# Feed-forward stages: moments of both token groups ahead of the first group's normalisation, second group normalised one tile per step, its features split one step sooner

## What was changed

The statistics (`bn_stats`, `bn_aggr`) of both groups and GpSimd's two operations on them are issued at the head of the stage, ahead of the first group's normalisation on VectorE; their buffers hold both groups. The second group's four tiles are normalised one a step, in steps 1 to 4, in place of two a step in steps 2 and 3. The high and low parts of its features are taken in steps 5 and 6, in place of 6 and 7. The transposes stay at the end of step 5 of TensorE's order. `ff8`, with one group, computes what it did in the same order.

```diff
@@ -1005,10 +1005,10 @@
     NG = tiles // GT
     N = GT * P
     with Scope(nc, name) as s:
-        stats = s.sb("stats", [P, GT, 6])
-        mv = s.sb("mv", [P, GT, 2])
-        vare = s.sb("vare", [P, GT])
-        rstd = s.sb("rstd", [P, GT])
+        stats = s.sb("stats", [P, NG, GT, 6])
+        mv = s.sb("mv", [P, NG, GT, 2])
+        vare = s.sb("vare", [P, NG, GT])
+        rstd = s.sb("rstd", [P, NG, GT])
         xn = s.sb("xn", [P, GT, D])
         XT = [[s.sb(f"XT{i}{p}", [P, DC, N], F32R) for p in "hl"] for i in range(2)]
         sil = [s.sb(f"sil{i}", [P, N]) for i in range(2)]
@@ -1149,17 +1149,17 @@
                     silu(g, f)
                     if g or f:
                         high(*divmod(g * FC + f - 1, FC))
-                    if g + 1 < NG and f in (6, 7):
-                        x_high(g + 1, f - 6)
+                    if g + 1 < NG and f in (5, 6):
+                        x_high(g + 1, f - 5)
             high(NG - 1, FC - 1)
 
         @block.gpsimd
         def _(pool):
             def inverse_std(g):
                 pool.wait_ge(mv_done, GT * (g + 1))
-                nc.gpsimd.tensor_scalar(vare[:, :], mv[:, :, 1], LN_EPS, None, ALU.add).then_inc(vare_done, 1)
+                nc.gpsimd.tensor_scalar(vare[:, g, :], mv[:, g, :, 1], LN_EPS, None, ALU.add).then_inc(vare_done, 1)
                 pool.wait_ge(vare_done, g + 1)
-                nc.gpsimd.tensor_tensor(rstd[:, :], vare[:, :], consts["minus_half"][:, 0:GT],
+                nc.gpsimd.tensor_tensor(rstd[:, g, :], vare[:, g, :], consts["minus_half"][:, 0:GT],
                                         ALU.pow).then_inc(rstd_done, 1)
 
             def accumulate(g, f):
@@ -1179,7 +1179,8 @@
                 nc.gpsimd.tensor_tensor(inv[:, :], msq[:, :], consts["minus_half"][:, 0:GT],
                                         ALU.pow).then_inc(inv_done, 1)
 
-            inverse_std(0)
+            for g in range(NG):
+                inverse_std(g)
             if convert is not None:
                 for dst, src in convert[:POOL_PART]:
                     nc.gpsimd.tensor_copy(dst, src).then_inc(pool_conv, 1)
@@ -1187,27 +1188,25 @@
                 for f in range(FC):
                     if rms and (g or f) and g * FC + f <= NG * FC:
                         accumulate(*divmod(g * FC + f - 1, FC))
-                    if g + 1 < NG and f == 1:
-                        inverse_std(g + 1)
                     if rms and g >= 1 and f == 3:
                         inverse_rms(g - 1)
 
         @block.vector
         def _(dve):
             def stat(g, j):
-                nc.vector.bn_stats(stats[:, j, :], X[:, g * GT + j, :]).then_inc(stat_done, 1)
+                nc.vector.bn_stats(stats[:, g, j, :], X[:, g * GT + j, :]).then_inc(stat_done, 1)
 
             def moments(g):
                 dve.wait_ge(stat_done, GT * (g + 1))
                 for j in range(GT):
-                    nc.vector.bn_aggr(mv[:, j, :], stats[:, j, :]).then_inc(mv_done, 1)
+                    nc.vector.bn_aggr(mv[:, g, j, :], stats[:, g, j, :]).then_inc(mv_done, 1)
 
             def normalise(g, tiles):
                 dve.wait_ge(rstd_done, g + 1)
                 if g >= 1:
                     dve.wait_ge(xt_done, DC * g)
                 for j in tiles:
-                    nc.vector.tensor_scalar(xn[:, j, :], X[:, g * GT + j, :], mv[:, j, 0:1], rstd[:, j:j + 1],
+                    nc.vector.tensor_scalar(xn[:, j, :], X[:, g * GT + j, :], mv[:, g, j, 0:1], rstd[:, g, j:j + 1],
                                             ALU.subtract, ALU.mult).then_inc(xn_done, 1)
 
             def x_low(g, c):
@@ -1254,6 +1253,10 @@
             for j in range(GT):
                 stat(0, j)
             moments(0)
+            for g in range(1, NG):
+                for j in range(GT):
+                    stat(g, j)
+                moments(g)
             normalise(0, range(GT))
             x_low(0, 0)
             x_low(0, 1)
@@ -1264,15 +1267,10 @@
                     if (g or f) and g * FC + f <= NG * FC:
                         low(*divmod(g * FC + f - 1, FC))
                     if g + 1 < NG:
-                        if f in (0, 1):
-                            stat(g + 1, 2 * f)
-                            stat(g + 1, 2 * f + 1)
-                        if f == 1:
-                            moments(g + 1)
-                        if f in (2, 3):
-                            normalise(g + 1, (2 * f - 4, 2 * f - 3))
-                        if f in (6, 7):
-                            x_low(g + 1, f - 6)
+                        if 1 <= f <= GT:
+                            normalise(g + 1, (f - 1,))
+                        if f in (5, 6):
+                            x_low(g + 1, f - 5)
                     if rms and g >= 1 and f == 3:
                         mean_square(g - 1)
                     add = scaled_add if rms else plain_add
```

## What the kernel has to compute

```python
def _layernorm(x, axis=-1, eps=1e-05):
    m = jnp.mean(x, axis=axis, keepdims=True)
    v = jnp.var(x, axis=axis, keepdims=True)
    return (x - m) / jnp.sqrt(v + eps)
...
        # _L0_ffn_ref: weights made ternary beforehand
        gu = jnp.einsum('bsd,hd->bsh', x, wq_gu)
        gate, up = jnp.split(gu, 2, axis=-1)
        h = jax.nn.silu(gate) * up
        hn = rms_norm(h)
        wq_p = ternary_quant(w_proj)
        return jnp.einsum('bsh,dh->bsd', hn, wq_p)
...
    x = x + _L0_attn_a_ref(_layernorm(x, axis=-1), ...)
    x = x + _L0_ffn_ref(_layernorm(x, axis=-1), ...)
    x = x + _L0_attn_b_ref(_layernorm(x, axis=-1), ...)
    x = x + _L0_ffn_ref(_layernorm(x, axis=-1), ...)
    x = x + _L1_attn_a_ref(_layernorm(x, axis=-1), ...)
    x = x + _L1_ffn_ref(_layernorm(x, axis=-1), ...)
    x = x + _L1_attn_b_ref(_layernorm(x, axis=-1), ...)
    x = x + _L1_ffn_ref(_layernorm(x, axis=-1), ...)
```

## The kernel as it stood

| | us |
|---|---|
| median of 3 runs | 1626.25 |
| the runs | 1626.25, 1699.28, 1625.98 |
| profiled execution, its own time | 1617.72 |
| span of its slowest core | 1615.9 |
| spans of the cores | 1608.3 to 1615.9 |
| PE busy (matmuls) | 1455.0 (90%) |
| DVE busy | 1048.4 (65%) |
| ACT busy | 851.6 (53%) |
| POOL busy | 352.7 (22%) |

### Its profile

How to read it: one execution, slowest core, us unless ns; L and a number is a source line. 1 busy time by engine, 2 the same in 40 slices (tenths; PEclk the granted TensorE clock), 3 DMA queues, 4 the chain that set the end, 5 groups by cost and what they waited for, 6 DMA issues and landing times. The chain is left out here.

```text
span 1615.9 us, 29728 instructions; the slowest of 8 cores (1608.3 to 1615.9 us)
## 1 busy us (share of the span) xinstructions
PE 1455.0 (90%) x11715; PEld 1026.3 (64%) x11715; DVE 1048.4 (65%) x2008; ACT 851.6 (53%) x1607; POOL 352.7 (22%) x396
## 2 busy tenths in 40 slices
PE   5999999999998877778877898998989998999998
PEld 4999999999996744547531222222222677899996
DVE  4777777777665444455479888888880434765662
ACT  3777776777766410015231677766776221444442
POOL 3223233233233411204440000000000001233320
PEclk9999999999999985579985899999998999999999
DMA  3101101100000010000521000000000002222200
GB/s 104 40 8 34 40 7 34 40 8 27 1 1 1 1 46 3 3 8 1 158 66 58 2 26 26 27 26 25 4 2 1 7 1 79 80 88 88 86 27 8
DMA packets 23995, 52.15 MB, mean 32 GB/s; under 512 B 9001, under 2 KB 11561, under 8 KB 21298
## 3 DMA queue, kind: packets, MB, share of 16 engines
q1 hardware_dynamic: 23858, 50.26, 9.8%
HBM read 47.81 MB, written 2.23 MB: 31 GB/s over the span
## 5 line engine op out<-in xcount | busy, mean ns | idle before, releaser
L2019 DVE TENSOR_REDUCE ga5m_nm<-ga5m_M 128x1 f32<-128x1024 f32 x256 | 303.1, 1218 | 46.0 <-PE ga5m_M L1877 45.8
L1976 ACT ACTIVATE ga5m_pr<-ga5m_E 128x1024 f32<-128x1024 f32 x341 | 262.3, 812 | 124.6 <-PE ga5m_E L1904 124.5
L1877 PE MATMUL ga5m_M<-ga_K,ga_Q 48*128 48x512 bf16 x512 | 183.8, 420 | 20.1 <-DVE ga5m_nm L2019 17.8
L1904 PE MATMUL ga5m_E<-ga_Q,ga_K 51*128 51x512 bf16 x512 | 174.4, 400 | 22.0 <-ACT ga5m_pr L1976 22.0
L1943 PE MATMUL ga5m_O<-ga5m_pr,ga_Vx 128*32 128x256 f32 x2048 | 165.7, 410 | 0.7 <-DVE ga_AO L2035 0.5
L288 POOL TENSOR_TENSOR all_X<-all_X,at_part 128x512 f32<-128x512 f32 x64 | 82.5, 1288 | 260.3 <-ACT at_part L475 260.3
L1904 PEld LDWEIGHTS ga5m_E<-ga_Q,ga_K 51*128 51x128 bf16 x512 | 36.1, 94 | 148.0 <-ACT ga5m_pr L1976 86.2
L602 DVE CUSTOM_DVE_ANT_0 at_S<-at_S,at_cap 128x128 f32<-128x128 f32 (+7 forms) x128 | 97.3, 760 | 19.2 <-PE at_S L333 19.2
L1943 PEld LDWEIGHTS ga5m_O<-ga5m_pr,ga_Vx 128*32 128x32 f32 x2048 | 45.2, 111 | 82.0 <-issue 51.1
L483 ACT ACTIVATE at_prob<-at_S,at_nmin 128x128 f32<-128x128 f32 (+7 forms) x128 | 94.8, 741 | 1.7 <-DVE at_nmin L602 1.7
L1225 DVE TENSOR_TENSOR ff_hf<-ff_sil,ff_up 128x512 f32<-128x512 f32 (+1 forms) x56 | 36.2, 646 | 87.0 <-ACT ff_sil L1125 87.0
(11 more groups left out here) (478 smaller groups left out, 4222.7 us busy)
## 6 DMA issues: line engine op xcount, KB each, us to landing
at_raw<-in_pack SPq DMA_DIRECT2D x8, 1027.0 KB, 6.1
at_slope<-in_slopes SPq DMA_DIRECT2D x16, 512.0 KB, 4.7
at_raw_qk<-in_qk SPq DMA_DIRECT2D x16, 256.0 KB, 5.2
at_raw_vo<-in_vo SPq DMA_DIRECT2D x16, 256.0 KB, 5.0
ga_Q<-ga_qs SPq DMA_DIRECT2D x16, 192.0 KB
ga_Q<-ga5m_mpart SPq DMA_DIRECT2D x192, 1.0 KB, 1.7
at_traw<-in_gu SPq DMA_DIRECT2D x8, 256.0 KB, 3.0
s_wug<-in_ug SPq DMA_DIRECT2D x1, 2048.0 KB, 15.6
```

The source lines that it names most:

```text
L1877: mm = nc.tensor.matmul(Mb[i % 2][:, x * 512:(x + 1) * 512], Q[n % SLOTS][0:FULL, qh, slot, q0:q0 + P], K[n % SLOTS][0:FULL, x * 512:(x + ...
L1904: mm = nc.tensor.matmul(Eb[:, e % 3, :], K[n % SLOTS][rows, kt * P:(kt + 1) * P], Q[n % SLOTS][rows, qh, j % 2 * 2 + j // 2, :], start=Tru ...
L1976: nc.scalar.activation(pr[:, a % NR:a % NR + b - a, :].rearrange("p a n -> p (a n)"), Eb[:, a % 3:a % 3 + b - a, :].rearrange("p a n -> p ...
L2019: nc.vector.tensor_reduce(nm[h % 2][:, r:r + 1], Mb[i % 2][:, :], AX.X, ALU.max, negate=True).then_inc(m_read, 1)
```

## Measured

New time over old: 0.9903, so faster.

The changed kernel takes 1608.29 us (median of 4 runs) where the kernel before took 1626.25 us. The ratio of its runs to those of before is 0.9903, interval 0.9876 to 0.993: about 16 us, 11 to 20, are gone. The forecast was 1618.5 us, with a range of 1611 to 1628.

The account below looks back on a forecast made before the run. TensorE was taken to bound the feed-forward stages. Wait between groups -6.4, normalisations -4 and heads +2.7 summed to -7.7 us from 1626.25, forecasting 1618.5 us, with 1611 to 1628 eight times in ten.

Parts of the forecast that it names:

- Wait between the groups: TensorE's wait for the second group's low features: 1.9 us saved in ff2 and ff4 each, all 2.6 in ff6, together 6.4.
- Normalisations beside GpSimd's additions: In ff2 and ff4, one tile a step leaves 1.7 us of waits for 2.2 plus slow-clock matmuls: about 4 us saved.
- Each normalisation stands behind one addition: Second group on VectorE: two normalisations took 2.80 us beside two GpSimd additions of 2.71, so each seems behind one.
- The heads pay 2.7 us: At three stage heads, second-group moments cost 0.4 us and GpSimd's second pair beside the first normalisation perhaps 0.5: 2.7 us lost.
- The collision with GpSimd's power: At the stage heads, in the strongest rival: heads lose 1.5 us each behind GpSimd's power; no separate chance given.
- The strongest rival to the forecast: TensorE waits 1 us a step in two stages, heads lose 1.5 us each, ending at 1631 us; no chance given.

## Review

### Why the kernel became faster, and why by twice the forecast

**The measured outcome and its main cause.** The three feed-forward stages of eight tiles lost 14.3 us of 213.5, and the kernel 1 per cent. The main cause is that the features of the second group are split one step sooner: alone, that takes 9.9 us off the stages (ratio of the kernel 0.9936, interval 0.9893 to 0.9979). It shortens TensorE's wait between the two groups from 3.1 to 1.1 us in `ff2` and `ff4` and removes 2.6 us in `ff6`, 6.6 us together, and with the wait goes the stretch at half clock behind it (3.4 us on most cores). The moments at the head with one tile a step take 6.0 us alone and 3.8 on top of it.

**The sum forecast 7.7 us less; the stages gave 14.3.** Term by term:

- *Wait between the groups, 6.4 us.* The main step that failed. The wait was priced by its length alone, and the half clock behind it was put at nothing. The waits themselves held: 6.6 us by the traces. But this part of the change alone gave 9.9 us, as each of `ff2` and `ff4` also lost the stretch at half clock behind the wait, some 1.5 us. With the kernel of before left in its order and its waits mostly filled with dummy matmuls, no core fell to half clock behind those of `ff2`, the granted clock of one core there rose from 0.91 to 1.00, and `ff2` and `ff4` took 3.1 us less each for two such stretches. The slow matmuls stood in the timeline of before (427 ns apart in place of 233), right behind both waits, and should have been counted: eight of them at 0.2 us are 1.5 us a stretch.
- *Normalisations beside GpSimd's additions, 4 us, by waits of 1.7 us a stage in place of 2.2 "and some slow-clock matmuls".* Near in size: with the whole order at the old addresses the waits fell by 0.2 us a stage (0.19 + 1.79 in place of 2.17), and the stretch behind them, 1.5 us a stage, went, about 3.5 us in all. In the changed kernel itself the waits did not fall at all: 0.25 + 2.39 us against 2.17. That the sum came out close is partly luck, as the reason given for the old wait was wrong (next point).
- *Each normalisation stands behind one addition.* Right for the tiles that start during an addition (1.40 and 1.50 us against 0.40 for one that meets none). The Trainium skill, in "SBUF — State Buffer", section "Who interferes with whom", says that VectorE and GpSimd share a pair of ports as an exclusive lock, and that issue order decides who blocks; the trace agrees (the low part, with two inputs in SBUF, took 1.63 us in place of 0.68 beside an addition). But why the old pair took 2.80 us was misread: what counted was not two tiles in a step but two additions in a row, piled up by GpSimd's work on the moments. With the moments alone moved, two tiles a step took 1.71 us, and TensorE's waits of the first group were 1.26 us, less than with one tile a step (1.98).
- *The heads pay 2.7 us.* Wrong, and the second largest part of the miss: from the first statistics to the first gate matmul `ff4` and `ff6` took 0.11 us more each, `ff2` 0.46 us less, as its four normalisations no longer meet GpSimd's casts (1.35 us in place of 1.94). Together 0.24 us gained, 2.9 us off the forecast. The collision with GpSimd's power that was feared did not show.
- *Not in the forecast: the addresses.* The larger moment buffers shift the rest by 128 bytes, and matmuls of 512 columns then follow at 229 ns, not 233. Alone this takes 0.9 us off the stages, and nothing measurable off the kernel (1.0001, 0.9962 to 1.004). In the changed kernel it is 199.9 to 199.2, 0.7 us: `ff6`, bound by TensorE, got 1.0 us of it, while `ff2` and `ff4` took slightly longer. There the faster pace moves the third tile under an addition (1.50 us where it is 0.40 at the old addresses), and the wait before the transposes grows from 1.79 to 2.39 us.

The account by runs: clock 6.2, waits and heads 7.4 (207.3 with the waits filled against 199.9 with the whole order at old addresses), addresses 0.7; together 14.3. The waits and heads read one by one from the traces give 6.6 + 0.4 + 0.2 = 7.2. The kernel with the waits filled had a ratio of 0.9987 (0.9939 to 1.0036), too wide to show 6.2 us, so the clock's part stands on the stage lengths. The rest of the kernel's 16 us, some 2 us, is within its interval of 11 to 20.

**The strongest rival to the forecast**, that TensorE would wait 1 us a step for tiles behind additions and the heads lose 1.5 us each, ending at 1631 us, did not come: one wait of 2.4 us remained, and the heads together cost nothing.

**What stays open.** When a wait is followed by half rate is not settled. In the kernel before, a wait of 2.18 us ahead of step 5 was, on all eight cores in `ff2`. In the changed one 2.39 us before the transposes was so on one core in eight in `ff2` and on none in `ff4`. A wait of 3.1 us between the groups was so on seven of eight cores before, on four of eight once the moments stood at the head with one tile a step, and with two tiles a step on five of eight in `ff2` and on all eight in `ff4`. And with the long waits filled, three cores of eight fell to half rate 2 us behind a wait of only 1.1 us near the end of `ff2`. The Trainium skill, "TensorE: Matmul & The Clock Gate", section "What's actually happening", says that a block sets the clock by how busy TensorE has been recently; the filled waits agree with that (0.91 to 1.00), and the cores that differ under one program show that the length of a single wait does not decide it. Nor was it tried which operand's address sets the pace of the matmuls.

### What to carry to other kernels

When TensorE waits for another engine, look at the granted clock and the spacing of the matmuls right behind the wait, and add what they lost: here a wait of 2 to 3 us mostly brought another 1.5. Filling a wait with dummy matmuls on a free bank tells this cost apart while the other engines keep their order. Here it took 3.1 us off each of two stages, though the time of the whole kernel did not show it. Before spreading work that collides with another engine's, see whether that engine's own work has piled up, and move what piled it.

### What the runs showed of the hardware that was not expected

- The spacing of back-to-back matmuls depends on where the operands lie in SBUF. With the stage's buffers 128 bytes further on, 512-column float32 matmuls followed at 229 to 230 in place of 233 ns on all eight cores and 256-column ones of `ff2` and `ff4` at 116.4 in place of 117.8, in two kernels with the shift against six without. In `ff6` the 256-column ones even followed at 114.4 ns on some cores and 117.8 on others of the same run.
- A half-rate stretch of 3.4 us cost about 1.5 us and one of 6.8 us about 2.6 (63.5, 65.1 and 66.1 us in `ff2` of cores under one program, with the moments at the head and one tile a step). Those behind waits of 2.1 us and more began between 1.2 us ahead of and 1.5 us behind the matmul that ended the wait (533.5 and 534.64 us on core 4 of the kernel before; 525.3 and 523.82 us on core 1 with the features one step sooner alone). Over all runs, slowed cores aside, those that began about 0.6 us or more ahead of that matmul lasted 6.8 us, and the others 3.4.
- Cores that run one program and show waits of the same length differ in whether the clock falls behind them, four against four in one case.
